# Bias added by VectorE from PSUM, x tile 7 quantised on GpSimd, and tensor_scalar in the inverse deviation

**Trace summary.** The page is one execution under the profiler, slowest core; times in us unless marked ns, Lnnn a source line. Parts: engine busy times, 40 slices in busy tenths (PEclk is TensorE's granted clock), DMA queues, the critical chain, the costliest instruction groups (busy, mean ns, idle before and its releaser), DMA issues.

```text
span 233.8 us, 2196 instructions; the slowest of 8 cores (227.0 to 233.8 us)
## 1 busy us (share of the span) xinstructions
PE 123.0 (53%) x714; PEld 87.3 (37%) x714; DVE 184.3 (79%) x220; ACT 153.8 (66%) x229; POOL 92.4 (40%) x55
## 2 busy tenths in 40 slices
PE   6300036333500000002966686987879695999995
PEld 2000034233400000002822262844457484688884
DVE  0369599989997989868799999998999999481111
ACT  2598998999999719980599983859954473240000
POOL 1000099798200006999000078745699622000000
PEclk9999999999999999999999999799979999599999
DMA  5999999999999999999997644049910100111111
GB/s 159 244 329 311 352 328 339 341 364 335 353 336 360 336 349 352 285 331 345 338 328 293 255 181 179 0 151 304 362 83 5 44 0 22 47 46 49 48 65 48
DMA packets 9232, 52.59 MB, mean 225 GB/s; under 512 B 1026, under 2 KB 3074, under 8 KB 3076
## 3 DMA queue, kind: packets, MB, share of 16 engines
q1 hardware_dynamic: 9220, 52.44, 66.0%
HBM read 50.34 MB, written 2.10 MB: 224 GB/s over the span
## 4 chain that ended last, share of the span: by engine, by line
DVE 36%; DMA 26%; PE 24%; issue 6%; ACT 4%; SPq 2%; DVEq 0%; ACTq 0%
PE ps_f L823 20%; DMA ctxo<-c_own 13%; DVE cmx L538 8%; DMA wq<-c_rest 7%; DMA stage<-c_rest 6%; DVE sqm L543 4%; DVE wq L579 4%; DVE ctxo L574 4%; DVE ln L654 2%; DVE f_lo L668 2%; DVE xo L643 2%; PE ps_att L750 2%; PE ps_t L721 2%; DVE xnT L562 1%; DVE xnT L574 1%
## 5 line engine op out<-in xcount | busy, mean ns | idle before, releaser
L721 PE MATMUL ps_t<-ident,nbuf 128*128 128x128 f32 x128 | 24.9, 359 | 48.5 <-POOL nbuf L368 22.9
L823 PE MATMUL ps_f<-f_hi,xnT 128*128 128x256 f16 x256 | 47.1, 287 | 4.3 <-DVE f_lo L700 2.4
L721 PEld LDWEIGHTS ps_t<-ident,nbuf 128*128 128x128 f32 x128 | 20.2, 186 | 55.2 <-POOL nbuf L368 26.5
L823 PE MATMUL ps_f<-f_lo,xnT 128*128 128x256 f16 x128 | 36.9, 288 | 0.0
L543 DVE TENSOR_REDUCE sqm<-ps_att 128x1 f32<-128x1024 f32 x22 | 26.2, 1216 | 8.8 <-ACT ps_att L435 8.7
L750 PE MATMUL ps_att<-wq,xqT 128*128 128x512 bf16 x112 | 26.3, 380 | 7.0 <-DVE wq L579 7.0
L823 PEld LDWEIGHTS ps_f<-f_hi,xnT 128*128 128x128 f16 x256 | 26.4, 103 | 9.5 <-issue 5.2
L742 PE MATMUL ps_t<-ident,sc 128*128 128x128 f32 x4 | 1.6, 410 | 46.0 <-DVE sc L630 25.7
L390 POOL TENSOR_TENSOR xnT<-xnT,dscr 128x1024 f32<-128x1024 f32 x6 | 14.1, 2356 | 26.7 <-ACT dscr L448 26.6
L708 DVE SCALAR_TENSOR_TENSOR xo<-ps_f,sc,xo 128x256 f32<-128x256 f32 x16 | 7.7, 481 | 17.5 <-PE ps_f L823 17.5
L424 ACT ACTIVATE f_hi<-stage 128x1024 f32<-128x1024 f32 x18 | 18.8, 1042 | 1.0 <-DMA stage<-x_rest 1.0
(11 more groups left out here) (126 smaller groups left out, 345.5 us busy)
## 6 DMA issues: line engine op xcount, KB each, us to landing
stage<-x_rest SPq DMA_DIRECT2D x9, 1024.0 KB, 21.4
stage<-fac SPq DMA_DIRECT2D x8, 1024.0 KB, 17.7
stage<-c_rest SPq DMA_DIRECT2D x7, 1024.0 KB, 14.8
ctxo<-fac SPq DMA_DIRECT2D x6, 1024.0 KB, 5.6
wq<-c_rest SPq DMA_DIRECT2D x5, 1024.0 KB, 14.6
xo<-x_own SPq DMA_DIRECT2D x4, 1024.0 KB, 11.5
ctxo<-c_own SPq DMA_DIRECT2D x4, 1024.0 KB, 27.4
wq<-x_rest SPq DMA_DIRECT2D x3, 1024.0 KB, 34.2
```

The lines of the kernel that those rows point to most:

```text
L721: last = pe.transpose(dst[:, k * P:(k + 1) * P], src[:, k * P:(k + 1) * P], ident[:, :])
L823: last = pe.matmul(dst, nT[:, t, s, k * P:(k + 1) * P], ff[:, cb, k, :], start=(k == 0 and i == 0), stop=(k == KT - 1 and i == len(parts) ...
```

**Timings so far.**

| | before |
|---|---|
| median of 3 runs | 236.0 us (233.06 to 238.26) |
| the profiled execution's time | 235.55 us |
| its span on the slowest core | 233.8 us (8 cores: 227.0 to 233.8) |
| VectorE busy | 184.3 us (79%) |
| ScalarE busy | 153.8 us (66%) |
| TensorE busy | 123.0 us (53%) |
| GpSimd busy | 92.4 us (40%) |
| chain that ended last | VectorE 36%, DMA 26%, TensorE 24%, issue 6%, ScalarE 4% |

**Computes.**

```python
def _layernorm(x, eps=1e-05):
    m = jnp.mean(x, axis=-1, keepdims=True)
    v = jnp.var(x, axis=-1, keepdims=True)
    return (x - m) / jnp.sqrt(v + eps)

def _fp8_quant_dequant(x):                      # one scale for the whole tensor
    amax = jnp.max(jnp.abs(x))
    scale = 448.0 / jnp.maximum(amax, 1e-12)
    q = jnp.clip(x * scale, -448.0, 448.0).astype(jnp.float8_e4m3fn)
    return q.astype(jnp.float32) / scale

# x, ctx: (4, 1024, 1024); mask: (4, 1, 1024); factors: (8, 1024, 1024); bias: (1024,)
x = x + jnp.einsum('bmk,bkn->bmn', _fp8_quant_dequant(_layernorm(x)), _fp8_quant_dequant(ctx)) + mask
mixed = jnp.einsum('btd,rde->bte', _layernorm(x), factors) / math.sqrt(8) + bias
out = x + mixed
```

**Modification.** In the inverse deviation two scalar_tensor_tensor instructions on 128 x 1 columns become tensor_scalar instructions with pointers to scalars. The bias row is no longer spread and copied to SBUF at the start: TensorE spreads it into the PSUM of the first products once these have been added (`bspread`), and VectorE instead of GpSimd adds it to x, 128 x 512 for each tile. Tile 7 of x is quantised by GpSimd instead of VectorE. The orders of all engines are written anew; that of ScalarE, left out below, now has `above.x7` and `floor.x7` too.

```diff
--- before.py
+++ after.py
@@ -55,7 +55,7 @@
 
 Q_EARLY = 5
 QSEQ = [('x', t) for t in range(Q_EARLY)] + [('c', k) for k in range(KT)] + [('x', t) for t in range(Q_EARLY, TB)]
-Q_POOL = [('x', t) for t in (0, 1, 2, 3, 5, 6)]
+Q_POOL = [('x', t) for t in (0, 1, 2, 3, 5, 6, 7)]
 Q_DVE = [q for q in QSEQ if q not in Q_POOL]
 Q_FLOOR_POOL = [('x', 0)]
 Q_FLOOR_ACT = [q for q in Q_POOL if q not in Q_FLOOR_POOL]
@@ -75,32 +75,33 @@
     offset.x3 above.x3 scale.x4 floor.x3 offset.x4
 """
 SCALAR_ORDER = """
...
 """
 VECTOR_ORDER = """
     round.c0 less.c0 round.c1 less.c1 round.c2 less.c2 round.c3 less.c3 round.c4 less.c4 round.c5
-    less.c5 round.c6 less.c6 round.c7 less.c7 ranks.4 add.0 add.1 add.2 inverse.0 ranks.5 inverse.1
-    ranks.6 low.0 inverse.2 ranks.7 low.1 add.3 ftop.0 add.4 inverse.3 low.2 inverse.4 fscale.0 add.5
-    flow.00 flow.01 round.x7 low.3 less.x7 inverse.5 add.6 result.00 twos.8 result.01 low.4 inverse.6
-    add.7 twos.9 low.5 twos.10 inverse.7 result.02 twos.11 twos.12 low.6 twos.13 twos.14 result.03
-    twos.15 low.7 ftop.1 result.04 fscale.1 result.05 flow.10 flow.11 result.06 flow.12 result.07
-    result.10 result.11 result.12 result.13 result.14 result.15 result.16 result.17
+    less.c5 round.c6 less.c6 round.c7 less.c7 ranks.4 add.0 ranks.5 add.1 inverse.0 add.2 ranks.6
+    inverse.1 add.3 low.0 ranks.7 inverse.2 add.4 low.1 add.5 twos.8 inverse.3 ftop.0 low.2 inverse.4
+    fscale.0 add.6 flow.00 bias.0 low.3 bias.1 flow.01 twos.9 bias.2 add.7 inverse.5 result.00 low.4
+    inverse.6 bias.3 result.01 twos.10 low.5 bias.4 twos.11 result.02 twos.12 low.6 inverse.7 twos.13
+    result.03 twos.14 result.04 twos.15 low.7 ftop.1 bias.5 fscale.1 bias.6 result.05 flow.10 result.06
+    flow.11 flow.12 bias.7 result.07 result.10 result.11 result.12 result.13 result.14 result.15
+    result.16 result.17
 """
 POOL_ORDER = """
-    round.x5 less.x5 fours.8 fours.9 round.x6 less.x6 fours.10 fours.11 fours.12 fours.13 fours.14
-    bias.0 bias.1 bias.2 fours.15 bias.3 bias.4 bias.5 bias.6 bias.7
+    fours.8 round.x5 round.x6 less.x5 fours.9 fours.10 fours.11 less.x6 round.x7 less.x7 fours.12
+    fours.13 fours.14 fours.15
 """
 TENSOR_ORDER = """
-    ranks.0 ranks.1 chunk.0 chunk.1 third.0 chunk.2 third.1 chunk.3 third.2 chunk.4 third.3 chunk.5
-    third.4 chunk.6 third.5 chunk.7 third.6 third.7 ranks.2 product.3 turn.0 ranks.3 turn.1 product.4
-    turn.2 product.5 fmax.0 product.6 turn.3 second.00 turn.4 second.01 product.7 turn.5 second.02
-    second.03 turn.6 second.04 turn.7 second.05 fmax.1 second.06 second.07 second.10 second.11 second.12
-    second.13 second.14 second.15 second.16 second.17
+    ranks.0 chunk.0 ranks.1 chunk.1 third.0 chunk.2 third.1 chunk.3 chunk.4 ranks.2 chunk.5 third.2
+    chunk.6 third.3 third.4 chunk.7 ranks.3 third.5 third.6 third.7 product.3 turn.0 product.4 turn.1
+    product.5 turn.2 product.6 fmax.0 turn.3 bspread.0 product.7 turn.4 second.00 second.01 turn.5
+    second.02 turn.6 second.03 second.04 turn.7 second.05 fmax.1 second.06 second.07 second.10 second.11
+    second.12 second.13 second.14 second.15 second.16 second.17
 """
 PE_STEPS = TENSOR_ORDER.split()
 TURN_AFTER_TOP = {int(w.split('.')[1]): sum(v.startswith('fmax') for v in PE_STEPS[:i])
@@ -153,7 +154,7 @@
         f_hi = sb("f_hi", [P, CB, KT, BW], F16)
         f_lo = sb("f_lo", [P, CB, KT, BW], F16)
         fs = f_lo[:, 1, :, :].rearrange("p k n -> p (k n)").bitcast(F32).rearrange("p (k n) -> p k n", n=BW)
-        biasb = sb("biasb", [P, OWN], F32)
+        biasr = sb("biasr", [1, OWN], F32)
         ident = sb("ident", [P, P], F32)
         negm = sb("negm", [P, NT], F32)
         ssq = sb("ssq", [P, NT], F32)
@@ -198,8 +199,7 @@
         sd_own, ra_own, root_done = (sem(n) for n in ("sd_own", "ra_own", "root_done"))
         ctop_ready, cmax_ready, xtop_ready, xmax_ready = (
             sem(n) for n in ("ctop_ready", "cmax_ready", "xtop_ready", "xmax_ready"))
-        mask_spread, bias_spread, mask_kept, bias_kept = (
-            sem(n) for n in ("mask_spread", "bias_spread", "mask_kept", "bias_kept"))
+        mask_spread, bias_spread, mask_kept = (sem(n) for n in ("mask_spread", "bias_spread", "mask_kept"))
         z_ready, sw_ready, sx_ready = sem("z_ready"), sem("sw_ready"), sem("sx_ready")
         xn_done, xnt_done, xnt_taken, masked = (sem(n) for n in ("xn_done", "xnt_done", "xnt_taken", "masked"))
         y_scaled, d_done, rounded = (sem(n) for n in ("y_scaled", "d_done", "rounded"))
@@ -305,7 +305,7 @@
                     sp.wait_ge(cabs_done, u + 1)
 
             sp.dma_start(rows[:, 0:D], mask).then_inc(mask_in, 16)
-            sp.dma_start(rows[:, D:D + OWN], bias).then_inc(bias_in, 16)
+            sp.dma_start(biasr[:, :], bias).then_inc(bias_in, 16)
             for w, u in ORDER:
                 if w == 'x' and u < OWN_U:
                     sp.dma_start(xo[:, UNIT * u:UNIT * (u + 1), :], x_own[u]).then_inc(x_in[u], 16)
@@ -377,8 +377,6 @@
                 s = f_slot(f)[0]
                 po.tensor_tensor(s[:, 0:D], s[:, 0:D], s[:, D:2 * D], ALU.add).then_inc(f_pooled, 1)
 
-            po.wait_ge(bias_kept, 1)
-
             def round_y(m):
                 y, d, _ = quantised(m)
                 if QSEQ[m] in Q_FLOOR_POOL:
@@ -399,12 +397,7 @@
                 subtract(QSEQ.index(q))
             po.wait_ge(*q_done(QSEQ.index(('c', KT - 1))))
 
-            def add_bias(t):
-
-                po.wait_ge(n_done, t + 1)
-                po.tensor_tensor(xo[:, t, 0:OWN], xo[:, t, 0:OWN], biasb[:, :], ALU.add).then_inc(biased, 1)
-
-            run_order(POOL_ORDER, {'round': round_y, 'less': subtract, 'fours': add_ranks, 'bias': add_bias})
+            run_order(POOL_ORDER, {'round': round_y, 'less': subtract, 'fours': add_ranks})
 
         def dev_out(s):
 
@@ -427,9 +420,6 @@
             def row_dev(c):
 
                 act.wait_ge(sum_done, c + 1)
-                if c == 2:
-
-                    act.wait_ge(bias_kept, 1)
                 if c >= len(dev_ps):
                     act.wait_ge(max_done, c - len(dev_ps) + 1)
                 act.activation(dev_ps[c % len(dev_ps)][:, :], x_tile(c)[0], ACT.Square, bias=negm[:, c:c + 1],
@@ -610,7 +600,6 @@
                 ctx_done = n
 
             spread_row(mask_spread, maskb, ps_t[:, :], mask_kept)
-            spread_row(bias_spread, biasb[:, :], ps_f[:, 0:OWN], bias_kept)
             for u in range(X_UNITS):
                 for c in range(UNIT * u, UNIT * (u + 1)):
                     dev_max(c)
@@ -651,8 +640,8 @@
                 steps[0] += 1
                 step(dve.reciprocal(a, s))
                 step(dve.tensor_scalar(r, v, a, a, ALU.mult, ALU.mult))
-                step(dve.scalar_tensor_tensor(r, r, -3.0, a, ALU.add, ALU.mult))
-                dve.scalar_tensor_tensor(ln_col(t, L_NMR), ln_col(t, L_SUM), -1.0 / D, r, ALU.mult, ALU.mult) \
+                step(dve.tensor_scalar(r, r, -3.0, a, ALU.add, ALU.mult))
+                dve.tensor_scalar(ln_col(t, L_NMR), ln_col(t, L_SUM), r, -1.0 / D, ALU.mult, ALU.mult) \
                     .then_inc(scale_done, 1)
 
             def low_n(t):
@@ -700,6 +689,12 @@
                 dve.scalar_tensor_tensor(f_lo[:, cb, k:k + n, :], f_sums(cb, p), col(FS[cb]),
                                          f_hi[:, cb, k:k + n, :], ALU.mult, ALU.subtract).then_inc(flo_done, 1)
 
+            def add_bias(t):
+
+                dve.wait_ge(bias_spread, 1)
+                dve.wait_ge(n_done, t + 1)
+                dve.tensor_tensor(xo[:, t, 0:OWN], ps_att[1][:, 0:OWN], xo[:, t, 0:OWN], ALU.add).then_inc(biased, 1)
+
             def result(cb, t):
                 g = FFN_SEQ.index((cb, t))
                 dve.wait_ge(biased, t + 1)
@@ -710,7 +705,7 @@
 
             run_order(VECTOR_ORDER, {'round': round_y, 'less': subtract, 'ranks': sum_ranks, 'twos': add_twos,
                                      'ftop': factor_top, 'fscale': factor_scale, 'flow': low_factors, 'add': add_att,
-                                     'inverse': ln_scale, 'low': low_n, 'result': result})
+                                     'inverse': ln_scale, 'low': low_n, 'bias': add_bias, 'result': result})
 
         @block.tensor
         def _(pe):
@@ -725,8 +720,6 @@
             for h in range(NH):
                 last = pe.matmul(ps_t[:, h * H:(h + 1) * H], ones, rows[:, h * H:(h + 1) * H], start=True, stop=True)
             last.then_inc(mask_spread, 1)
-            pe.wait_ge(bias_in, 16)
-            pe.matmul(ps_f[:, 0:OWN], ones, rows[:, D:D + OWN], start=True, stop=True).then_inc(bias_spread, 1)
 
             for t in range(TB):
                 pe.wait_ge(xn_done, t + 1)
@@ -809,6 +802,12 @@
                 pe.wait_ge(ftop_ready, cb + 1)
                 pe.wait_ge(lo_done, TOP_AFTER_TURN[cb])
                 spread_top(FTOP).then_inc(fmax_ready, 1)
+
+            def spread_bias(i):
+
+                pe.wait_ge(bias_in, 16)
```

(10 more changed lines are left out.)

**Effect.** Faster: a run takes 4.2% less time than it did.

| | before | after |
|---|---|---|
| median | 237.13 us (4 runs, 233.06 to 238.27) | 224.66 us (4 runs, 224.3 to 225.42) |
| after / before | | 0.9583, 95% interval 0.9471 to 0.9696 |
| the profiled execution's time | 235.55 us | 224.3 us |
| its span on the slowest core | 233.8 us | 222.5 us |
| VectorE busy | 184.3 us | 174.9 us |

The kernel is 4.2% faster, by the interval 3.0 to 5.3%, or 9.8 us of 236 (7.2 to 12.5). In this comparison the two profiled spans differ by 11.3 us, and the start of the last eight groups by 11.65.

A forecast was written before the change was run, and what follows sets the result against it. VectorE was taken to set the pace between 135 and 210 us, before an unchanged 21.13 us of TensorE. Its terms, 7.4 + 4.6 - 5.2 = 6.8 us, were taken as 6.5: 236.0 - 6.5 = 229.5 us, range 224.5 to 234.0.

The forecast's parts named there:

- The step from the rows to the mechanism: Inverse deviation on VectorE: scalar_tensor_tensor waits for GpSimd's 2.35 us addition to end, tensor_scalar with pointers takes 0.28 us without waiting.
- The term for the form: Inverse deviation on VectorE: 16 instructions at 0.28 us are 4.5 us, so 7.4 of the 11.9 us go.
- the price of the bias: On VectorE: eight bias additions reading PSUM without waits, about 0.65 us each, add 5.2 us.
- The term for tile 7: Tile 7's quantising leaves VectorE: 3.4 us first pass, wait included, about 1.2 second, together 4.6 us removed.
- The sum: VectorE between 135 and 210 us: 7.4 + 4.6 - 5.2 = 6.8 us less, taken as 6.5 us.
- The rival's way: GpSimd's tile 7 delays last four factor sums 4.7 us, TensorE idles, its clock falls: about 238 us; chance 0.05.

**Why the prediction was right about the cause and low on the size.**

The prediction was 229.5 us, 6.5 less than 236.0, within 224.5 to 234.0. Measured were 224.66 us at a ratio of 0.958: a gain of 9.8 us (7.2 to 12.5), half as large again as forecast. The time is just inside the range (by the ratio and 236.0 it would be 226.2 us).

**The main cause** is the form of two instructions on 128 x 1 columns. As scalar_tensor_tensor with both tensors in SBUF they took 11.9 us for eight tiles in the kernel before; as tensor_scalar with a pointer they take 3.4. With only these two lines changed in the kernel before the time fell from 234.2 to 227.35 us (ratio 0.967, 0.9605 to 0.9738), by the ratio 7.7 us or about four fifths of the gain. With only these two lines put back into the changed kernel it took 237.96 us, 1.2% more than the kernel before (0.7 to 1.6%), where the changed kernel takes 4.2% less.

**The step from the rows to the mechanism held.** It read the mechanism off one pair of rows: an instruction that ends with GpSimd's, behind a tensor_scalar that doesn't. Beside an idle GpSimd the old form took 0.16 us, less than the new form's 0.21, and beside a busy one up to 2.27 us. One such instruction ended within 0.01 us of GpSimd's (144.76 and 144.75). The Trainium skill, "SBUF — State Buffer", section "SBUF: two separate sides", describes such a wait as an exclusive lock on a shared port pair, for VectorE instructions in a 2-port mode, or with two SBUF inputs against a GpSimd instruction that reads SBUF. The trace agrees: the 128x1 instructions with two SBUF inputs waited beside GpSimd's instructions on SBUF tiles, and the 128x1024 instruction that reads one input from PSUM took 1.22 us throughout.

**The term for the form came out nearly right, as errors in it cancelled.** It took 0.28 us for each new instruction, from one with two pointers; with one pointer they took 0.21. So 8.5 us went from these lines instead of 7.4. With the form changed alone VectorE's busy time fell by 6.2 us only, as its other instructions waited 2.3 us more for GpSimd, and its idle time fell by 2.7 us, which the term didn't hold. The time fell by 7.7 us (6.1 to 9.3).

**The step that failed was the price of the bias.** Its move to VectorE was booked as 5.2 us added, from the busy time of the eight additions. That busy time was right: eight additions of 0.68 us are 5.5. What was left out is what the same additions on GpSimd do to VectorE's other instructions. With the bias back on GpSimd the kernel took 225.52 us (0.961 of the kernel before), level with the changed one, although VectorE was rid of 5.5 us: its additions of factor halves waited 6.1 us more. So the bias cost about nothing (the two ratios differ by 0.3%, less than their intervals), and not 5.2 us.

**The term for tile 7 was about right.** It was booked as 4.6 us removed, of which 2.2 were a wait for GpSimd. With tile 7 back on VectorE the kernel was 1.7% slower than the changed one with the passes in one place, about 4 us with an interval that overlaps the changed kernel's, and 1.25% or 2.9 us with an addition moved besides. In both, VectorE on some cores also waited through several of GpSimd's sums that ran without a gap, once 8.90 us for an addition of 0.68, once 5.36 for a pass of 1.22. Tile 7, bias and orders together were booked as a loss of 0.6 us; beside the new form they gave some 2 us (0.967 to 0.958), but the intervals of the two ratios overlap. Beside the old form they cost 1.2%, so their worth depends on the form.

**The sum left out VectorE's idle time.** In the kernel before, VectorE waited 2.98 us on the slowest core for the second factor maximum, since TensorE finished 24 matmuls at 1.2 GHz first, 5.28 us instead of 2.64; it had idled 1.57 and 1.45 us shortly before. On four of the eight cores of the same execution that wait was 0.38 us. Three of these had idled 1.56 and 1.45 us too and kept the full clock, so what made the clock fall on the others is open. In the kernel after the wait is gone on all cores, and the granted clock up to the last groups rose from 0.87 to 0.99. With the form alone it was 0.38 us on the slowest core, so in these profiles the 2.6 us came with the form. By the windows VectorE's idle time fell by 3.2 us, its busy time by 9.2. The prediction named a falling clock only as a way to a slower kernel.

**The rival's way didn't open.** It had tile 7 hold up GpSimd's last four factor sums, the sums hold up the second factor maximum, and TensorE idle for them. The sums didn't gate that maximum in either kernel: in the kernel before they ended at 181.0 us and VectorE's last addition that needs them began at 198.8; in the kernel after it was 171.6 and 190.2. A delay of 4.7 us had some 18 us to hide in. With tile 7 back on VectorE they ended earlier still, at 164.1 us, and the kernel was slower.

Left open is how much each of tile 7, bias and orders gives by itself: the two runs with tile 7 back moved a wait as well, and the orders were never changed alone.

**What to carry to other kernels.**

Look in the groups for instructions on one column whose mean is several times the shortest of their kind, and lay their ends beside GpSimd's: if they coincide, write them so that only one input is a tensor in SBUF (a pointer to a scalar for the other, or an input in PSUM). Price a move between VectorE and GpSimd by what it does to VectorE's instructions with two SBUF inputs, not by its own busy time; in this kernel 5.5 us of additions moved for nothing, since 6.1 us of waits stood against them. A run of GpSimd instructions without a gap is a risk for such an instruction: here it cost up to 8.2 us. To put the run where VectorE reads PSUM is an idea that no run here tests. And where the slowest core sets the time, read the same step on several cores: the long wait stood on three of eight.

**What was not expected of the hardware.**

One VectorE instruction waited through several of GpSimd's, not only for the one at work: 8.90 us for a 0.68 us addition, to the end of four GpSimd additions of 2.3 us each without a gap. That was so on three cores. On the five others of the same execution the same addition, begun as long after the run's start (0.95 us against 0.96), got in when GpSimd's first one ended, and took 1.97 us. So neither the program nor the moment decides between the two, and what does is open. The Trainium skill, "SBUF — State Buffer", section "SBUF: two separate sides", has the first to start hold the ports "for the whole instruction". If VectorE came next whenever one ends, the wait would be at most one GpSimd addition, 2.4 us, an estimate from that page and the row of two in 4.71 us. The five cores agree with it, with a wait of 1.3 us; on the three the wait was 8.2 us.
